# A two-layer image kernel: queue order at image borders, the gates' inner layer by rows of pixels, two gate buffers

### Which function is being tuned?

```python
x = x + layer0(group_norm(x))          # 8 images, fp32
# in layer 0:
xf = jnp.fft.fft2(x)
out_f = abs(ifft2(softmax_attention(xf)))              # 8 heads of 16 channels
g = conv1x1(xf.real, w1, b1)                           # 128 -> 8 channels
g = relu(batch_norm(g))
g = sigmoid(conv1x1(g, w2, b2))                        # 8 -> 128 channels
out_f_l = jnp.abs(jnp.fft.ifft2(g * xf))
fsa = conv1x1(concat([out_f, out_f_l]), projf_w)
ssa = spatial_attention_and_convs(x)                   # 3x3 and 5x5 grouped
out = fsa + ssa
# layer 1: x = x + selective_scan_layer(group_norm(x)), not touched
```

### What does the change do?

The products for the hidden image take `w1t` as the stationary operand and four rows of pixels at a time as the moving one; the result is stored by chunks of 2048 pixels to a new DRAM tensor `hidden` and read back with image rows on the partitions. The softmax of the frequency attention moves ahead of the hidden image's transform. The sigmoids of the gates alternate between two buffers; the products for the next group wait for each bank's sigmoid instead of the multiplications. At an image border, the first columns of the next image are issued first, then the `x1` and `gn2` stores, then one quarter of the padded rows; the other three quarters follow behind the columns of the transform's first tiles. VectorE waits for the `x1` stores before the transform and for the `gn2` store behind it, and TensorE does the first two tiles of the next image ahead of the `gn2` products. The three stores of the attention's output are issued one by one, with the kernels' loads between them. Cut to its core:

```diff
@@ -197,8 +197,9 @@
         wk = lambda o, n: work[:, o:o + n]
         xh = wk(0, 4096).rearrange("p (s c w) -> p s c w", s=2, w=P)
         AB = wk(4096, 1024).rearrange("p (s c u) -> p s c u", s=2, u=P)
-        T8 = wk(5120, 1024).rearrange("p (w j) -> p w j", j=JG)
-        gates = wk(0, UG * P).rearrange("p (u c) -> p u c", c=P)
+        T8 = wk(5120, 1024).rearrange("p (j w) -> p j w", j=JG)
+        hidden = wk(6400, 1024).rearrange("p (q n) -> p q n", q=2)
+        gates2 = [wk(UG * P * i, UG * P).rearrange("p (u c) -> p u c", c=P) for i in range(2)]
         Z = wk(2048, 2048).rearrange("p (s c n) -> p s c n", s=2, c=4)
         Yb = wk(4096, 1024).rearrange("p (s c w) -> p s c w", s=2, w=P)
...
@@ -544,8 +545,10 @@
         s_xr = count("s_real_copied", NK + 1)
         s_xi = count("s_imag_copied", NK)
         s_gram = count("s_gram", 1)
-        s_t8 = count("s_hidden", 2)
-        s_t8c = count("s_hidden_copied", 2)
+        s_t8 = count("s_hidden", 8)
+        s_t8c = count("s_hidden_copied", 8)
+        s_t8st = [sem(f"s_hidden_stored_{i}") for i in range(2)]
+        s_t8l = sem("s_hidden_columns_loaded")
         s_h1 = count("s_hidden_stage1", 2)
...
@@ -750,7 +753,6 @@
                     mark(name + "_done")
 
 
-                dve.wait_ge(s_gst, b * 16 + 16)
                 def xi_copy(t):
...
                 for t in range(NK):
                     xi_copy(t)
                     xr_copy(t)
 
                 dve.wait_ge(s_xr.sem, s_xr.at(b, NK))
                 V.scalar_tensor_tensor(XR[0:1, :, 0], rows[0:1, P:], float(HW), XR[0:1, :, 0], ALU.mult, ALU.add).then_inc(s_xr.sem, 1)
+
+                dve.wait_ge(s_gst, b * 16 + 16)
 
                 def softmax(name, width, mask):
...
@@ -824,15 +825,20 @@
                 link(V.tensor_scalar(mix16[:, :, 0], mix_t[:, :, :], HWEIGHT, None, ALU.mult))
                 link(V.scalar_tensor_tensor(mix16[:, :, 1], mix_t[:, :, :], HWEIGHT, mix16[:, :, 0], ALU.mult, ALU.subtract))
                 mark("f_mix")
+                for hf in range(2):
+                    dve.wait_ge(s_h1.sem, s_h1.at(b, hf + 1))
+                    src = bk[2 + hf][:, :].rearrange("p (j u) -> p u j", j=4)
+                    link(V.tensor_copy(A8[:, :, 4 * hf:4 * hf + 4], src[:, 0:HALF, :]))
+                    V.tensor_copy(B8[:, 1:64, 4 * hf:4 * hf + 4], src[:, HALF:, :]).then_inc(s_h1c.sem, 1)
                 for g in range(NUG):
                     dve.wait_ge(s_sig.sem, s_sig.at(b, 4 * g + 4))
                     n_u = min(UG, U64 - g * UG)
                     if n_u < UG:
                         for i in range(2):
-                            V.tensor_tensor(XLAST[:, i, :], XLAST[:, i, :], gates[:, n_u, :], ALU.mult).then_inc(s_gx.sem, 1)
+                            V.tensor_tensor(XLAST[:, i, :], XLAST[:, i, :], gates2[g % 2][:, n_u, :], ALU.mult).then_inc(s_gx.sem, 1)
                     for X in (XR, XI):
                         part = X[:, :, g * UG:g * UG + n_u]
-                        V.tensor_tensor(part, part, gates[:, 0:n_u, :].rearrange("p u c -> p c u"), ALU.mult).then_inc(s_gx.sem, 1)
+                        V.tensor_tensor(part, part, gates2[g % 2][:, 0:n_u, :].rearrange("p u c -> p c u"), ALU.mult).then_inc(s_gx.sem, 1)
 
 
                 dve.wait_ge(s_gx.sem, s_gx.at(b, 2 * NUG + 2))
...
@@ -1079,21 +1085,34 @@
                     c0 = 16 * i + 8 * hf
                     sp.dma_start(xh[:, i % 2, 8 * hf:8 * hf + 8, :], x[bass.ds(e, 1), c0:c0 + 8, :, :].rearrange("a c h w -> h (a c) w")).then_inc(sxh[i % 2], 16)
 
-            def start(e):
+            def first_columns(e):
                 for i in range(2):
                     columns(e, i)
-                for i in range(4):
+
+            def padded_rows(e, i):
                     sp.dma_start(xpad[:, 2 + 32 * i:34 + 32 * i, 2:2 + P], x[bass.ds(e, 1), :, 32 * i:32 * i + 32, :].rearrange("a c h w -> (a c) h w")).then_inc(sxp[i], 16)
 
             for kk in range(NK):
                 next_rows(0, kk, kk % 2)
             sp.wait_ge(s_edge, 4)
-            start(0)
+            first_columns(0)
+            padded_rows(0, 0)
 
             def image(b, more):
                 for i in range(2, 8):
                     sp.wait_ge(s_s1.sem, s_s1.at(b, 4 * (i - 1)))
                     columns(b, i)
+                    if i < 5:
+                        padded_rows(b, i - 1)
+                sp.wait_ge(s_st.sem, s_st.at(b, NK))
+                for q in range(8):
+                    sp.wait_ge(s_t8c.sem, s_t8c.at(b, q + 1))
+                    for i in range(4):
+                        c0 = 2048 * q + 512 * i
+                        sp.dma_start(hidden_d[:, c0:c0 + 512], hidden[32 * i:32 * i + JG, q % 2, :]).then_inc(s_t8st[q % 2], 16)
+                for i in range(2):
+                    sp.wait_ge(s_t8st[i], b * 256 + 256)
+                sp.dma_start(T8, hidden_d[:, :].rearrange("j (h w) -> h j w", w=P)).then_inc(s_t8l, 16)
                 for g in range(NK):
                     sp.wait_ge(s_abs.sem, s_abs.at(b, g + 1))
                     sp.dma_start(y_d[0:1, 8 * (g // 2) + g % 2:8 * (g // 2) + 8:2, :, :].rearrange("a c h w -> h (a c) w"), Yb[:, g % 2, :, :]).then_inc(s_yst[g % 2], 16)
...
@@ -1107,13 +1126,16 @@
 
                 rows_loop(sp, body)
                 sp.wait_ge(s_of.sem, s_of.at(b, NK))
-                for i, (c0, c1) in enumerate(((kept[1], kept[2]), (0, kept[1]), (kept[2], HW))):
+                def heads_part(i, c0, c1):
                     sp.dma_start(of_d[0:1, :, c0:c1].rearrange("a c n -> (a c) n"), region[:, c0:c1]).then_inc(s_ofst[i], 16)
 
+                heads_part(0, kept[1], kept[2])
                 sp.wait_ge(s_ofst[0], b * 16 + 16)
                 sp.dma_start(WB, wts[:, kept[1]:kept[2]]).then_inc(s_wl, 16)
+                heads_part(1, 0, kept[1])
                 sp.wait_ge(s_ofst[1], b * 16 + 16)
                 sp.dma_start(WA, wts[:, kept[0]:kept[1]]).then_inc(s_wla, 16)
+                heads_part(2, kept[2], HW)
                 sp.wait_ge(s_ofst[2], b * 16 + 16)
                 for n, dst in enumerate((WV, WC)):
                     sp.dma_start(dst, wts[:, kept[2 + n]:kept[3 + n]]).then_inc(s_vl, 16)
...
@@ -1142,10 +1164,12 @@
                 if more:
                     sp.wait_ge(s_pf.sem, s_pf.at(b, NJ))
                     sp.wait_ge(s_lf.sem, s_lf.at(b, NJ))
-                    start(b + 1)
+                    first_columns(b + 1)
                 sp.wait_ge(v.sem, v.at(b, LINKS))
                 store(NK - 1, 1)
                 sp.dma_start(gn2[bass.ds(b, 1), :, :].rearrange("a c n -> (a c) n"), col(4, 2)).then_inc(s_gst, 16)
+                if more:
+                    padded_rows(b + 1, 0)
 
             with sp.Fori(0, B - 1) as b:
                 image(b, True)
...
@@ -1188,6 +1212,16 @@
             for step in (norm_mean, norm_var, norm_rows):
                 step(0)
 
+            def stage1(b, t):
+                pe.wait_ge(sxh[t // 4 % 2], b * 128 + 32 * (t // 8) + 32)
+                pe.wait_ge(s_ab.sem, s_ab.at(b, t - 1))
+                for c in range(4):
+                    m = mm(bk[t % 2][:, c * P:(c + 1) * P], xh[:, t // 4 % 2, 4 * (t % 4) + c, :], k["fwd"], start=True, stop=True)
+                m.then_inc(s_s1.sem, 1)
+
+            stage1(0, 0)
+            stage1(0, 1)
+
...
@@ -1232,14 +1258,22 @@
                 m.then_inc(s_gram.sem, 1)
 
                 pe.wait_ge(s_xn.sem, s_xn.at(b, 4))
+                for q in range(8):
+                    pe.wait_ge(s_t8c.sem, s_t8c.at(b, q - 1))
+                    if q >= 2:
+                        pe.wait_ge(s_t8st[q % 2], b * 256 + 64 * (q // 2))
+                    for i in range(4):
+                        r = 2 + 16 * q + 4 * i
+                        m = mm(bk[q % 2][32 * i:32 * i + JG, :], w1t[:, :], xpad[:, r:r + 4, 2:2 + P], start=True, stop=True)
+                    m.then_inc(s_t8.sem, 1)
+                small_mm(VL["f_rows"], (bk[7][:, 0:P], k["ones"], diag[:, 0:P]))
+                pe.wait_ge(v.sem, v.at(b, VL["f_soft"]))
+                mm(bk[7][:, 0:P], sq[0], k["mixc"], start=True, stop=True)
+                mm(bk[7][:, P:2 * P], sq[0], k["mixs"], start=True, stop=True).then_inc(m_.sem, 1)
+                pe.wait_ge(s_t8l, b * 16 + 16)
                 for hf in range(2):
-                    for c in range(64 * hf, 64 * hf + 64):
-                        m = mm(bk[hf][:, (c % 64) * JG:(c % 64 + 1) * JG], xpad[:, 2:2 + P, 2 + c], w1t[:, :], start=True, stop=True)
-                    m.then_inc(s_t8.sem, 1)
-                for hf in range(2):
-                    pe.wait_ge(s_t8c.sem, s_t8c.at(b, 2))
                     for j in range(4 * hf, 4 * hf + 4):
...
                 gate_flat = gate_w[:, :, :].rearrange("p u c -> p (u c)")
                 for g in range(NUG):
                     pe.wait_ge(s_rel.sem, s_rel.at(b, g + 1))
-                    pe.wait_ge(s_sig.sem, s_sig.at(b, 4 * g))
```

(43 more changed lines are left out.)

### What does the profiler show before the change?

How to read it: one execution, slowest core, us unless ns; L and a number is a source line. 1 busy time by engine, 2 the same in 40 slices (tenths; PEclk the granted TensorE clock), 3 DMA queues, 4 the chain that set the end, 5 groups by cost and what they waited for, 6 DMA issues and landing times.

```text
span 26373.7 us, 331836 instructions
## 1 busy us (share of the span) xinstructions
PE 23677.5 (90%) x109025; PEld 14205.1 (54%) x109025; DVE 19928.2 (76%) x23929; ACT 13080.9 (50%) x18719; POOL 12340.4 (47%) x4613
## 2 busy tenths in 40 slices
PE   5998989999899998999888898988888888888888
PEld 4776877767687776867533333333333333333333
DVE  2664736556363654736899999999999999999999
ACT  1313222131321313122477777777777777777777
POOL 0000000000000000000399999999999999999998
PEclk7998989999898998989999999999999999999999
DMA  2222121222202122120344444444444444444444
GB/s 64 66 77 75 36 79 37 76 75 67 84 21 69 62 77 75 41 72 33 138 168 164 192 166 190 167 167 191 165 191 165 168 188 170 186 171 166 191 167 162
DMA packets 854279, 3179.23 MB, mean 121 GB/s; under 512 B 66089, under 2 KB 329658, under 8 KB 567354
## 3 DMA queue, kind: packets, MB, share of 16 engines
q1 hardware_dynamic: 853818, 3173.25, 32.5%
HBM read 2880.71 MB, written 292.30 MB: 120 GB/s over the span
## 4 chain that ended last, share of the span: by engine, by line
PE 32%; DVE 8%; issue 6%; ACT 3%; DMA 1%; DVEq 0%; ACTq 0%; POOL 0%; SPq 0%; POOLq 0%
PE yp L1961 15%; PE pj L1917 8%; DVE hid L2184 4%; DVE hid L2190 3%; PE pj L1946 2%; PE pj L1976 2%; PE pj L1934 2%; PE pj L1925 2%; PE yp L1953 1%; ACT t L2043 1%; DMA img<-x 1%; DMA bc<-bc_rows 1%; DVE delta L2226 1%; ACT xn L2057 1%; ACT du L2091 1%
## 5 line engine op out<-in xcount | busy, mean ns | idle before, releaser
L2292 POOL TENSOR_TENSOR hid<-hid,bc 128x2048 f32<-128x2048 f32 x2048 | 7815.7, 3816 | 908.2 <-DVE carry L2198 905.6
L1961 PE MATMUL yp<-hid,ident 128*128 128x512 f32 x16384 | 7346.8, 597 | 430.1 <-POOL hid L2292 430.1
L2266 POOL TENSOR_SCALAR_AFFINE_SELECT ident<-ident 128x128 f32<-128x128 f32 x1 | 0.3, 294 | 12865.4 <-DVE ident L2151 12865.4
L1961 PEld LDWEIGHTS yp<-hid,ident 128*128 128x128 f32 x16384 | 3040.8, 189 | 4629.9 <-issue 3958.9
L2184 DVE TENSOR_TENSOR_SCAN hid<-da,carry,t 128x512 f32<-128x512 f32 x3968 | 4857.7, 1266 | 111.0 <-DVE carry L2198 12.4
L2190 DVE TENSOR_TENSOR_SCAN hid<-t,carry,hid 128x512 f32<-128x512 f32 x3968 | 4828.1, 1258 | 31.7 <-ACT t L2032 30.7
L2285 POOL TENSOR_TENSOR hid<-bc,du 128x1024 f32<-128x1024 f32 x2048 | 4102.3, 2003 | 197.9 <-PE yp L1961 170.5
L1160 PE MATMUL bk<-region 128*128 128x256 f16 (+2 forms) x32688 | 3945.6, 279 | 30.6 <-ACT region L1484 19.2
L1160 PEld LDWEIGHTS bk<-region 128*128 128x128 f16 (+2 forms) x32688 | 3398.6, 119 | 610.0 <-issue 175.7
L2032 ACT ACTIVATE t<-delta,v_a 128x512 f32<-128x512 f32 x4096 | 2660.0, 681 | 1572.8 <-DVE hid L2190 1569.7
L1917 PE MATMUL pj<-xn,w_x 128*128 128x512 f32 x4096 | 2375.6, 734 | 1078.4 <-ACT xn L2057 1030.5
(11 more groups left out here) (286 smaller groups left out, 23596.1 us busy)
## 6 DMA issues: line engine op xcount, KB each, us to landing
bc<-bc_rows SPq DMA_DIRECT2D x1024, 2048.0 KB, 7.2
work<-in_shift_d SPq DMA_DIRECT2D x256, 512.0 KB, 3.8
work<-in_x SPq DMA_DIRECT2D x256, 256.0 KB, 2.7
work<-in_x SPq DMA_DIRECT2D x128, 512.0 KB, 4.8
xpad<-in_x SPq DMA_DIRECT2D x32, 2048.0 KB, 18.6
gated<-work SPq DMA_DIRECT2D x256, 256.0 KB, 2.2
region<-gated SPq DMA_DIRECT2D x256, 256.0 KB, 3.0
region<-heads SPq DMA_DIRECT2D x256, 256.0 KB, 3.2
```

Source lines behind the costliest of these rows:

```text
L1961: m = nc.tensor.matmul(yp[:, h, :], ident[:, :], hid[:, k % 4, n, :], start=False, stop=(g == G - 1 and n == 3), skip_group_check=True)
L2292: nc.gpsimd.tensor_tensor(hid[:, k % 4, :, :], hid[:, k % 4, :, :], bc[:, g, 1, :, :], ALU.mult).then_inc(s_hc.sem, 1)
```

### How long did it take before?

| what | us |
|---|---|
| time before, median of 3 runs | 26372.54 |
| the profiled execution: its time, its span | 26375.87, 26373.7 |
| TensorE busy over the span | 23677.5 (90%) |
| VectorE, ScalarE busy over the span | 19928.2 (76%), 13080.9 (50%) |
| stretch 3404 to 3722 (end of one image, front of the next): products of 8 columns for `T8`, x256 | 59.8 busy |
| same stretch: multiplication by the gates, x10 | 29.4 busy, 2.988 each |
| two successive tiles of the transform, steady | 2.61 apart |
| last link of `gn2` on VectorE in this image | 3413.63 |
| issue to landing, 3400 to 3460, median: padded rows 2048 KB, columns 512 KB | 18.9, 6.3 |
| same stretch: the last `x1` store (256 KB), the `gn2` store (1 KB) | 14.7, 7.8 |
| issue to landing over the span: columns 512 KB, `gated` store 256 KB | 4.8, 2.2 |

### Faster or slower?

Run time went down by 2.5%.

The changed kernel takes 25717.43 us (median of 4 runs, 25715.07 to 25722.16) against 26372.32 us before: 654.9 us less. The ratio is 0.9752, with a 95% interval of 0.9733 to 0.9772, so it is faster by over 2%. The kernel before was timed four times too; one of its timings, 30887.07 us, is far above the other three (26367.89 to 26372.54) and is left out of the ratio.

A forecast was written before the change was run, and what follows sets the result against it. Where the change acts, in layer 0, TensorE was taken to set the end, with waits at three places. Gains of 168, 216, 58, 76 and 5 us sum to 523 of 26372.5: 25850, stated as 25860 us, range 25740 to 26000.

The forecast's parts named there:

- Border: Layer 0's image borders: with stores ahead of most rows VectorE starts near 3417, returning about 24 us seven times, 168 us.
- Hidden image: Hidden layer's products, layer 0: 59.81 us become 27.5, or about 31 with store delays; with the sigmoid path, 216 us net.
- The store delays: Inside the hidden image's stage: each chunk's four stores delay the product two chunks later, making 27.5 us about 31.
- From the stage to the first sigmoid: Hidden stage's end to first sigmoid: 23 us becomes about 25; store and load add about 9, softmax moves into their shadow.
- Gates: Gate groups in layer 0: two buffers hide four 1.83 us sigmoid waits per image, 7.3 us, 58 us in all.
- Kernel loads: Loads for the convolutions: kernel about 13 us earlier, last store about 14 later; about 9.5 us remain, eight times, 76 us.
- First image: At the first image of layer 0: five us more gained.
- The forecast's rival: Hidden layer: small stores landing in 14.7 us cost 34 us more per image; other gains eaten, 26645 us; slower: 0.02.

### Why was the prediction wrong?

The forecast was 25860 us with a range of 25740 to 26000; the time is 25717.4 us, 23 us under the range. The gain was forecast as 523 us and is 655. The main cause of the gain, and of the miss, is the hidden image: its 32 products run four at a time, and were charged one after the other. With it alone made as before, the changed kernel took 26040.1 us instead of 25717.4.

- **Border: 24 us, seven times, 168 us. Right.** The transform's stage went from 116.5 to 93.4 us, 23.1 less. With the padded rows back ahead of the stores the kernel took 25885.4 us, 167.9 more, of which 11 belong to the first image and some 157 to the borders. VectorE's first operation on the new image then waited 29.29 us for the `x1` store, which landed 13.8 us after its issue; in the changed kernel it lands after 5.4 us. The Trainium skill's page "DMA: Bandwidth & Descriptors", section "Queues, rings and completion order", says that each DMA engine takes descriptors in the order of the ring; these landings agree.
- **Hidden image: 59.8 to 31 us, of which 27.5 for the products and 3.5 for waits on stores. The step that failed.** The 32 products of 512 columns were charged one after the other, 0.86 us each, as two of them had run in the kernel before. In the new kernel four neighbouring products write four different groups of 32 output partitions, and run side by side: four take 1.05 us in a row of their own, 16 take 3.63 us. When only the order was changed, so that four neighbours wrote the same group, the same 16 took 8.84 us and the kernel 110.4 us more. With four buffers in place of two, which removes most waits on stores, the whole stage took 9.5 us, not 27.5. With two buffers it took 17.0 us in the image read, 42.8 less than before and not 28.8. The Trainium skill's page "TensorE: Matmul & The Clock Gate", section "Why this matters for your kernels", states the rule: outputs of small products at partitions 32j run concurrently, 2.38 times faster with three of 32 columns. The trace agrees, here with four groups: one by one, at 0.43 us from record to record, 16 products would take 13.8 us (an estimate), and they take 3.63 us, 3.8 times less.
- **The store delays: 3.5 us per image within that stage. Too small; that it fits the kernel's time is luck.** TensorE waited 6.8 us for stores within the 17.0 us. With four buffers the stage became 8.0 us shorter, but the kernel took 25692.1 us, only 25.4 us or 3.2 per image less, as the way to the first sigmoid became 1.6 us longer and layer 1 ran 11 us longer for a reason that is open.
- **From the stage to the first sigmoid: 23 us before, 25 forecast. Wrong by 7 us.** It took 18.1. The softmax chain did move into the shadow of the store and the load, as forecast, but the way from the loaded columns to the first sigmoid was charged at its old length, in which TensorE had the softmax's product ahead of its first product for the gates. With the old hidden image and the new place of the softmax, the first sigmoid came 17.2 us after the stage instead of 23.0.
- **Gates: 7.3 us, eight times, 58 us. Right.** 38.9 to 31.3 us in the stage, and with one buffer the kernel took 60.9 us more, with VectorE's waits of 1.81 us back.
- **Kernel loads: 9.5 us, eight times, 76 us. Right in mechanism, a little large.** TensorE starts 12.9 us earlier and ScalarE waits 15.1 us longer; 7.3 us remain. With the three stores together the kernel took 64.4 us more.
- **First image: 5 us. Too small.** It gains some 12 us besides what every image gains, and 11 of them went when the padded rows were put back ahead. In the kernel before, TensorE waited 12.68 us at 309.25 for the third group of columns, which was issued behind 8 MB of padded rows; the changed kernel has no such wait in this stretch.

The sum missed by 132 us. Over all eight images, the hidden image and the way to the sigmoid gained 45.9 us on average where 27 were forecast, 151 us more in all. The first image adds another 7 and the gates 3; the kernel loads take back 18 and the border 7. That adds up to 136 us, against the 132 by which the sum missed.

The forecast's rival, that small stores would land as slowly as a 256 KB store at the border, did not come about: the stores of `hidden` delay TensorE by at most 2.36 us in the rows shown. Its 26645 us are 26372.5 plus eight times 34, so the 34 us were counted against the kernel before; counted against the forecast's own stage, which was 27 us shorter, they would leave 7 us of loss per image, 26429 us with all other gains gone.

### What carries over to other kernels?

Before a row's duration is put on a new product, look at which output partitions its neighbours write: with 8 stationary columns, products to different groups of 32 partitions shared TensorE's time here, and the order in the program decided how far (3.63 or 8.84 us for the same 16). Many products of few moving columns, each with a stationary load of its own, can be worth turning round even when that costs a trip through DRAM, if another chain, here the softmax, can run meanwhile: the stage went from 59.8 to 17.0 us. And in front of a shared transfer queue, a small store that a later stage waits for belongs ahead of bulk loads: behind 8 MB the `x1` store landed after 13.8 us, ahead of them after 5.4.

### What was unexpected of the hardware?

- 16 products of 512 fp32 columns with 8 stationary columns took 3.63 us when neighbours wrote different groups of 32 partitions and 8.84 us when four in a row wrote the same group in four banks.
- In the old hidden stage TensorE's records fill the 59.81 us without a gap, and yet the granted clock is 0.51 of full speed, the level of 1.2 GHz; in the Gram stage before it, also without a gap, it is 0.98, the level of 2.4 GHz. With the hidden image made as before it was 0.51 again. The low clock cost this stage next to nothing. Its products alone in the kernel before, at the high level and then at the low one, in the view of windows (TensorE, its weight loads, VectorE, then the granted clock):

```profile
3598.09:3599.82 1.73, 1.73 (x8) 1.73 (x8) 0.00 (x0) 1.00 0.00 0
3599.82:3657.90 58.08, 58.08 (x249) 57.98 (x249) 0.00 (x0) 0.50 0.00 1
```

That is 0.22 us a record at 2.4 GHz and 0.23 at 1.2 GHz: over 256 records a difference of at most some 4 us (an estimate), and in both the weight loads fill the time as the products do. So nearly all of the 42.8 us comes from the shape and the order of the products and not from the clock. The low level does reach into the next stages: the clock there is 0.63 and 0.60 before, 0.68 and 0.72 after.
